# Three reorderings in a one-core language-model tower: the embedding attention, the gate's last two quads, the experts' bias product

**Profiler page.** The page is one execution under the profiler, slowest core; times in us unless marked ns, Lnnn a source line. Parts: engine busy times, 40 slices in busy tenths (PEclk is TensorE's granted clock), DMA queues, the critical chain, the costliest instruction groups (busy, mean ns, idle before and its releaser), DMA issues. The chain is left out here.

```text
span 870.3 us, 20449 instructions
## 1 busy us (share of the span) xinstructions
PE 713.8 (82%) x7740; PEld 481.8 (55%) x7740; DVE 602.0 (69%) x857; ACT 353.0 (41%) x561; POOL 446.8 (51%) x249
## 2 busy tenths in 40 slices
PE   3577769886999999999999999985899769977774
PEld 3365534445777777777777777764677423322231
DVE  3578738888999999999999999992577521000014
ACT  2356624443455555455554444543455321210000
POOL 1579600003999999999999999992112100000000
PEclk9789989998999999999999999996999959868775
DMA  5100000000001010000000000003920279999977
GB/s 112 49 2 0 1 1 0 0 0 14 8 14 38 14 36 12 6 12 12 12 12 9 9 12 12 14 14 83 404 59 2 74 313 374 418 413 421 413 318 248
DMA packets 49212, 86.34 MB, mean 99 GB/s; under 512 B 5553, under 2 KB 32753, under 8 KB 49169
## 3 DMA queue, kind: packets, MB, share of 16 engines
q1 hardware_dynamic: 45616, 83.33, 26.2%
q10 hardware_dynamic: 3552, 2.43, 0.9%
HBM read 76.31 MB, written 9.44 MB: 99 GB/s over the span
## 5 line engine op out<-in xcount | busy, mean ns | idle before, releaser
L896 POOL TENSOR_TENSOR read<-state,q_pos 128x1024 f32<-128x1024 f32 x128 | 300.4, 2365 | 28.7 <-DVE state L1005 22.4
L1005 DVE TENSOR_TENSOR_SCAN state<-fac,ps_up 128x1024 f32<-128x1024 f32 x128 | 290.0, 2277 | 8.6 <-ACT fac L940 8.6
L940 ACT ACTIVATE fac<-ps_xf 128x1016 f32<-128x1016 f32 x128 | 130.2, 1018 | 176.3 <-PE ps_xf L1039 159.9
L1039 PEld LDWEIGHTS ps_xf<-hot,xtab 64*128 64x128 f32 x2048 | 125.4, 188 | 58.0 <-ACT fac L940 43.8
L1039 PE MATMUL ps_xf<-hot,xtab 64*128 64x128 f32 x2048 | 148.4, 284 | 11.0 <-ACT fac L940 8.9
L1039 PE MATMUL ps_up<-hot,utab 64*128 64x128 f32 x2048 | 139.9, 276 | 19.5 <-DVE state L1005 19.5
L1039 PEld LDWEIGHTS ps_up<-hot,utab 64*128 64x128 f32 x2048 | 126.4, 189 | 25.1 <-issue 17.8
L905 POOL TENSOR_TENSOR utab<-tab 128x1024 f32 (+1 forms) x32 | 64.5, 2015 | 94.5 <-SPq L85 94.5
L1084 PE MATMUL ps_o<-read,sel 128*32 128x256 f32 x1024 | 82.7, 395 | 3.7 <-POOL read L896 3.7
L1635 DVE COPY h_t<-ps_ht 128x512 f32<-128x512 f32 x16 | 10.5, 687 | 79.9 <-PE ps_ht L1664 79.8
L995 DVE TENSOR_TENSOR xtab<-tab,ps_k 128x1024 f32<-128x1024 f32 x64 | 59.5, 929 | 1.5 <-PE ps_k L1031 1.5
(11 more groups left out here) (200 smaller groups left out, 981.9 us busy)
## 6 DMA issues: line engine op xcount, KB each, us to landing
w_sb<-in_L_ffn_w SPq DMA_DIRECT2D x32, 2048.0 KB, 20.1
rec_out<-osb SPq DMA_DIRECT2D x128, 32.0 KB, 1.5
ao<-rec_out SPq DMA_DIRECT2D x8, 512.0 KB, 4.1
out_dram<-h SPq DMA_DIRECT2D x8, 256.0 KB, 2.5
out_dram<-h ACTq DMA_DIRECT2D x8, 256.0 KB, 3.1
tok<-in_x SPq DMA_DIRECT2D x2, 512.0 KB, 10.8
exp_out<-eo SPq DMA_DIRECT2D x8, 128.0 KB, 18.5
oq<-exp_out SPq DMA_DIRECT2D x8, 128.0 KB, 3.0
```

Of the source, the lines that this page charges most:

```text
L896: nc.gpsimd.tensor_tensor(read[n % 2][:], state[n % 4][:].rearrange("p (b i t) -> p b i t", b=2, i=IB), q_pos[x.s][:, :, x.k].unsqueeze(2) ...
L940: nc.scalar.activation(fac[n % 2][:].rearrange("p (n t) -> p n t", t=T)[:, :, 1:], ps_x[:].rearrange("p (n t) -> p n t", t=T)[:, :, 1:], A ...
L1005: nc.vector.tensor_tensor_scan(state[n % 4][:], fac[n % 2][:], ps_u[n % 2][:], 0.0, ALU.mult, ALU.add)\
L1039: last = nc.tensor.matmul(dst[:, b * 512 + col * T:b * 512 + (col + 1) * T], stationary[rows], pos[rows], start=True, stop=True)
```

**Timings so far.**

| what | value |
|---|---|
| median of 3 runs (lowest, highest) | 870.27 us (868.08, 873.67) |
| profiled execution | 872.05 us, span 870.3 us, mean TensorE clock 0.918 |
| first block, to the second's first instruction | 0 to 29.58 us |
| last two quads of the gate part | 690.3 to 710.45 us |
| experts, 740 to 850 us | 392 GB/s, DMA engines busy 0.97 of the time, TensorE 84.12 us of 110 |
| issue to landing, Wq, Wk | 3.2 us, 3.6 us (issued at 0.81 and 1.30 us) |
| issue to landing, tokens | 10.8 us (two loads, first issued at 1.81 us) |
| expert weights | 32 loads of 2,048 KB |

**Reference program.**

```python
emb = emb_W.T[x] + emb_b                                  # (32, 128, 256)
q, k, v = (heads(emb @ W.T + b) for W, b in qkv)          # 16 heads of 16
ctx = softmax(q @ k.T / sqrt(16)) @ v
h = layernorm2d(ctx @ Wo.T + bo + emb)
h = h + recurrent_attention(layernorm(h))                 # a scan over 128 steps
x2 = layernorm(h)
probs = softmax(x2 @ gate_w.T + gate_b, axis=tokens)
vals, idx = top_k(probs per expert, 8)                    # 32 experts
merged = einsum('bked,bke->bed', x2[idx], vals)
o = gelu(concat(merged, 1) @ w1) ; o = concat(o, 1) @ w2  # w1 (32, 257, 1024), w2 (32, 1025, 256)
out = h + scatter_add(idx, o * vals)
```

**Modification.** In the first block, `start` moves from the end of SyncE's program to the head of TensorE's. TensorE's first wait is for the identity alone. The pairing of sequences changes from neighbours to `r` and `r + 16`, so that the tokens of one partition are contiguous in the load; the final store has the matching order. Evicting `q` moves from VectorE to ScalarE; the keys' bias and head mask become one instruction, and the orders of ScalarE, VectorE and TensorE in the block change. In the gate part's last block, VectorE and TensorE get an order of their own; ScalarE's, GpSimd's and SyncE's stay. In the experts, the bias product moves behind the weights' products, so that `l1` rises without it, and ScalarE signals `mq` and `sel` apart. VectorE's and GpSimd's ordering semaphores are now shared by all blocks.

```diff
@@ first block, SyncE
-                src = a["x"].rearrange("(r s) t -> s r t", s=2)[s]
-                sp.dma_start(tok[s * C:(s + 1) * C], src.partition_broadcast(C)).then_inc(ld_x, 16)
+                src = a["x"].rearrange("(s r) t -> s (r t)", s=2)[s]
+                sp.dma_start(tok[s * C:(s + 1) * C].rearrange("p r t -> p (r t)"), src.partition_broadcast(C))\
+                    .then_inc(ld_x, 16)
...
-            m["start"](sp)
@@ first block, ScalarE
             for n in range(2):
                 copy_weights(n)
+            act.wait_ge(bq_ok, START + 1)
+            act.wait_ge(q_mm, START + 1)
+            for k in range(KT):
+                last = nc.scalar.activation(q_t[:, k], ps[4][:, k * P:(k + 1) * P], ACT.Identity,
+                                            bias=bq_s[:, k:k + 1], scale=float(D) ** -0.5)
+            last.then_inc(q_ok, 1)
+            copy_weights(2)
             act.wait_ge(c1_ok, START + 1)
             nc.scalar.activation(cnt1[:], cnt1[:], ACT.Ln).then_inc(ln_ok, 1)
-            for n in range(2, 4):
-                copy_weights(n)
+            copy_weights(3)
@@ first block, VectorE
+            def keys(k):
+                nc.vector.scalar_tensor_tensor(k_heads[:, k], ps[1][:, k * C:(k + 1) * C].unsqueeze(1)
+                                               .broadcast_to([P, GB, C]), bqk[:, 1, k:k + 1],
+                                               col_head[:].unsqueeze(2).broadcast_to([P, GB, C]), ALU.add, ALU.mult)\
+                    .then_inc(k_ok, 1)
...
+            keys(0)
             dve.wait_ge(ln_ok, START + 1)
...
+            keys(1)
@@ first block, TensorE
-            pe.wait_ge(masks, START + 1)
+            m["start"](pe)
+            pe.wait_ge(id_ok, START + 1)
@@ gate part, last block, VectorE
+            h2_statistics(QUADS - 1)
+            softmax_input(QUADS - 2)
+            normalise_h2(QUADS - 1)
+            pick(QUADS - 2)
+            softmax_input(QUADS - 1)
+            pick(QUADS - 1)
@@ gate part, last block, TensorE
+            transpose_x2(QUADS - 2)
+            merge(QUADS - 3)
+            logits(QUADS - 2)
+            transpose_sums(QUADS - 3)
+            transpose_x2(QUADS - 1)
+            transpose_picks(QUADS - 2)
+            logits(QUADS - 1)
+            merge(QUADS - 2)
+            transpose_sums(QUADS - 2)
+            transpose_picks(QUADS - 1)
+            merge(QUADS - 1)
+            transpose_sums(QUADS - 1)
@@ experts, TensorE, first_layer
-                for n in range(2):
-                    cols = slice(n * 512, (n + 1) * 512)
-                    nc.tensor.matmul(ps_1[s][:, cols], sel[s][:].rearrange("x j b -> x (j b)"), b1[:, cols],
-                                     start=True, stop=False, skip_group_check=True)
                 for k in range(KT):
                     pe.wait_ge(w1_ld[s][k], START + 16 * i + 16)
...
                     last.then_inc(l1[s], 1)
+                pe.wait_ge(sel_ok, START + 2 * i + s + 1)
+                for n in range(2):
+                    cols = slice(n * 512, (n + 1) * 512)
+                    last = nc.tensor.matmul(ps_1[s][:, cols], sel[s][:].rearrange("x j b -> x (j b)"), b1[:, cols],
+                                            start=False, stop=True, skip_group_check=True)
+                last.then_inc(h1_mm, 1)
@@ combine
-        dst = out.rearrange("(q p s) t e -> q s t p e", s=2, p=2)
+        dst = out.rearrange("(s q p) t e -> q s t p e", s=2, p=2)
```

More of the change, by code:

```diff
@@ L86, in start @@
             fresh.clear()
-        m = {"start": start}
+        m = {"start": start, "vch": Chain(nc.vector, sem("v_chain")), "pch": Chain(nc.gpsimd, sem("p_chain"))}
         m["rec_out"] = nc.dram_tensor("rec_out", [B, E, T], F32, kind="Internal").ap()
@@ L169, in token_attention @@
     bqk = sb("bqk", [P, 2, KT])
+    bq_s = sb("bq_s", [P, KT])
     bv_b, bo_b = sb("bv_b", [P, E]), sb("bo_b", [P, E])
@@ L194, in token_attention, with weights @@
         ld_e, ld_bq, ld_bv, ld_x = (sem(n) for n in ("ld_e", "ld_bq", "ld_bv", "ld_x"))
-        masks, w_tp, w_cp = sem("masks"), sem("w_tp"), sem("w_cp")
+        id_ok, bq_ok, masks, w_tp, w_cp = (sem(n) for n in ("id_ok", "bq_ok", "masks", "w_tp", "w_cp"))
         emb_ok, q_mm, q_ok, k_ok = (sem(n) for n in ("emb_ok", "q_mm", "q_ok", "k_ok"))
         s_mm, e_tp, c_dg, c_mm, c1_ok, ln_ok = (sem(n) for n in ("s_mm", "e_tp", "c_dg", "c_mm", "c1_ok", "ln_ok"))
-        vch = sem("v_chain0")
+        def weights(eng, n):
+            w = ("L0_tok_Wq", "L0_tok_Wk", "L0_tok_Wv", "L0_tok_Wo")[n]
+            eng.dma_start(w_nat[:, n], a[w].rearrange("(k p) i -> p k i", p=P)).then_inc(ld_w[n], 16)
         @block.sync
         def _(sp):
-            def weights(n):
-                w = ("L0_tok_Wq", "L0_tok_Wk", "L0_tok_Wv", "L0_tok_Wo")[n]
-                sp.dma_start(w_nat[:, n], a[w].rearrange("(k p) i -> p k i", p=P)).then_inc(ld_w[n], 16)
             for n in range(2):
-                weights(n)
+                weights(sp, n)
             for s in range(2):
-                src = a["x"].rearrange("(r s) t -> s r t", s=2)[s]
-                sp.dma_start(tok[s * C:(s + 1) * C], src.partition_broadcast(C)).then_inc(ld_x, 16)
+                src = a["x"].rearrange("(s r) t -> s (r t)", s=2)[s]
+                sp.dma_start(tok[s * C:(s + 1) * C].rearrange("p r t -> p (r t)"), src.partition_broadcast(C))\
+                    .then_inc(ld_x, 16)
             for n in range(2, 4):
-                weights(n)
-            m["start"](sp)
+                weights(sp, n)
         @block.scalar
@@ L227, in copy_weights, with copy_scores @@
                 nc.scalar.copy(w_t[:, n], ps[n][:].rearrange("p (k o) -> p k o", k=KT)).then_inc(w_cp, 1)
+            def copy_scores(k):
+                act.wait_ge(s_mm, START + k + 1)
+                nc.scalar.copy(score[:, k * GB:(k + 1) * GB], ps[k][:].rearrange("p (h c) -> p h c", c=C))
             for n in range(2):
                 copy_weights(n)
+            act.wait_ge(bq_ok, START + 1)
[5 more added lines that the diff above has]
+            copy_weights(2)
             act.wait_ge(c1_ok, START + 1)
             nc.scalar.activation(cnt1[:], cnt1[:], ACT.Ln).then_inc(ln_ok, 1)
-            for n in range(2, 4):
-                copy_weights(n)
+            copy_weights(3)
             act.wait_ge(ln_ok, START + 1)
             nc.scalar.preload_act_table(ACT.Exp)
+            copy_scores(0)
             for k in range(2):
@@ L240, in _ @@
                 nc.scalar.copy(logc[:, k * PAIRS // 2:(k + 1) * PAIRS // 2], ps[6 + k][:].rearrange("p (r c) -> p r c", c=C))
-            for k in range(KT):
-                act.wait_ge(s_mm, START + k + 1)
-                nc.scalar.copy(score[:, k * GB:(k + 1) * GB], ps[k][:].rearrange("p (h c) -> p h c", c=C))
+            copy_scores(1)
         @block.gpsimd
         def _(pool):
-            pch = Chain(pool, sem("p_chain0"))
+            pch = m["pch"]
             pch.link(nc.gpsimd.memset(ident[:], 0.0))
-            pch.link(nc.gpsimd.affine_select(out=ident[:], in_=ident[:], compare_op=ALU.not_equal, fill=1.0,
-                                             base=0, pattern=[[-1, P]], channel_multiplier=1))
+            nc.gpsimd.affine_select(out=ident[:], in_=ident[:], compare_op=ALU.not_equal, fill=1.0, base=0,
+                                    pattern=[[-1, P]], channel_multiplier=1).then_inc(id_ok, 1)
             for s in range(2):
@@ L273, in _ @@
                 pch.link(nc.gpsimd.tensor_copy(m["sel"][:, q].rearrange("p (h q) -> p h q", q=4)[:, :, q], col_head[:]))
+            pool.wait_ge(ld_bq, START + 32)
+            nc.gpsimd.tensor_scalar(bq_s[:], bqk[:, 0], float(D) ** -0.5, None, ALU.mult).then_inc(bq_ok, 1)
         @block.vector
         def _(dve):
-            ch = Chain(dve, vch)
+            ch = m["vch"]
             dve.wait_ge(ld_e, START + 32)
@@ L290, in _ @@
             ch.link(nc.vector.tensor_scalar(absent[:], cnt[:], 1.0, 0.0, ALU.subtract, ALU.min))
+            def keys(k):
[3 more added lines that the diff above has]
+                    .then_inc(k_ok, 1)
+            dve.wait_ge(ld_bq, START + 32)
+            dve.wait_ge(q_mm, START + 1)
+            keys(0)
             dve.wait_ge(ln_ok, START + 1)
@@ L337, in _ @@
                 for ki in range(KT):
-                    last = nc.tensor.matmul(ps[4][:, 2 * P + ko * C:2 * P + (ko + 1) * C],
+                    last = nc.tensor.matmul(ps[1][:, ko * C:(ko + 1) * C],
                                             w_t[:, 1, ki, ko * P:(ko + 1) * P], emb_t[:, ki, 0:C],
@@ L341, in _, with scores @@
             last.then_inc(q_mm, 1)
[L342 to L350, removed]
+            def scores(k):
                 pe.wait_ge(k_ok, START + k + 1)
@@ L353, in _ @@
                                  start=True, stop=True).then_inc(s_mm, 1)
+            for n in range(2, 4):
+                transpose_weights(n)
             pe.wait_ge(w_cp, START + 3)
```

(35 more changed lines are left out.)

2 lines of the change are left out of this document (1 added, 1 removed).

**Estimate beforehand.** The prediction took the first block as bound by a chain of latencies and the experts by DMA, 0.97 busy. Gains of 8.5 + 0.7 + 3.9 = 13.1 us gave 857.2 us, range 853 to 862 us.

**After the run.** Run time went down by 1.2%.

The changed kernel takes 859.11 us, median of 4 runs (856.96 to 861.66), beside 870.39 us (868.08 to 873.67) before: a ratio of 0.9876, 95% interval 0.9852 to 0.9900, about 11.3 us faster. Measured again on another occasion, median of 5 runs, it took 859.76 us, ratio 0.9865 (0.9845 to 0.9885). The first profiled execution after took 861.66 us with a span of 859.9 us.

A forecast was written before the change was run, and what follows sets the result against it.

The forecast's parts named there:

- First block, forecast 8.5 us: First block, a chain of latencies: the second block was to start near 21 us instead of 29.58, 8.5 us less.
- Its two terms: First block: token load landing at 8 to 9 us, count ending near 12.5; the steps behind it adding about 8.
- the contiguous load: First block: the token load, awaited until 15.12 us before, was taken to land at 8 to 9 us.
- What follows the load: First block: after the count's end near 12.5 us, logarithm, diagonal, product, copy and interleaved keys add about 8 us.
- The early start: Head of the first block: TensorE begins near 4.2 us instead of 9.09, its products of q and k done near 11.
- Experts, forecast 3.9 us: Experts, bound by DMA: with the bias product behind, first buffer release and whole weight stream come about 3.9 us earlier.
- The slack of TensorE: Experts: the bias delays each second layer by 2 to 3.5 us, which TensorE's waits for weights should absorb.
- Gate's last block, forecast 0.7 us: Gate's last block: last transposes start near 696.4 instead of 698.89 us, but ScalarE's order holds the last exponential; 0.7 us gained.

**Why the prediction was right, and which of its terms was not.**

The forecast was 857.2 us, from three gains of 8.5, 0.7 and 3.9 us; measured were 859.11 us and 11.3 us of gain. The main cause of the outcome is the first block. In three profiles with the old one the second block began at 27.98 to 29.58 us, mean 28.85; in seven with the new one unaltered at 21.79 to 22.71, mean 22.21: 6.6 us of the 11.3. With the first block changed alone the kernel took 865.21 us against 869.78, 4.5 us less by the ratio, and with only the old token rows put back the changed kernel lost 2.9 of its gain by the ratios.

- **First block, forecast 8.5 us, measured 6.6.** The mechanism was right: a chain from the token load through count, logarithm and products. Its two terms were both mis-sized, in opposite directions, and that they made up for each other in part is luck. I took the contiguous load to land at 8 to 9 us, and the comparison that waits for it starts at 11.6 to 12.2. The forecast left the load 6 to 7 us from its first issue; it takes 8.1 to 8.5 us from issue to landing, instead of 9.7 to 10.8 with the old rows. I blamed the weights that share the engines. With Wv and Wo held back until the tokens had landed, the comparison came only 0.2 to 0.7 us earlier, and with the bias loads held back too it still started at 10.67 us. What is left is the load's own time or that of Wq and Wk ahead of it, which weren't moved. Whether it is the source row that goes to 64 partitions wasn't tried either.
- **What follows the load.** From the comparison to the second block the forecast allowed 12 to 13 us, and it takes 10.2 to 10.9, where the old order takes 14.3 to 14.6. Before, TensorE waited 3.26 us for the logarithms' diagonal with scores and value table still to do, and its four products took 3.78 us; after, other products fill that time, and the four take 1.96. By the means of these profiles 2.6 us of the 6.6 lie ahead of the comparison and 4.1 behind it.
- **Rows or order.** With the old rows of 512 bytes put back in the changed kernel the second block began at 25.95 us, which gives the rows 3.7 us of the 6.6 and the new order with the early start the rest; by the start of the comparison in the profiles above, the rows' part is nearer 2.6. The early start alone gave no gain (second block at 28.17 us, 872.01 us in all). The forecast opened with it. That the new order needs it is likely, since its products would otherwise begin 4.1 to 4.6 us later, but the new order without it was not tried.
- **A part of the miss is the starting point.** The forecast counted from 29.58 us, the latest of the three old profiles, and their mean is 0.7 us earlier.
- **Experts, forecast 3.9 us, measured 3.7.** From the first copy of the operands to the first reload of weights the old order takes 7.58 to 8.08 us and the new one 3.91 to 4.20. With the bias moved alone the kernel took 864.86 us against 869.78. The stretch from that reload to the last eviction is 130.3 us before and after in the two first profiles, at 394 GB/s. The slack of TensorE did absorb the later bias, as said.
- **Gate's last block, forecast 0.7 us, about 1.0 measured** in the profiles (19.55 to 20.26 us with the old orders, mean 20.0; 18.98 to 19.16 with the new). The reason given for so little was right: the last exponential was held by ScalarE's untouched order. Put ahead of the copies it made the block 17.56 us long. In device time the orders' part is not shown: alone they gave a ratio of 1.0017 (0.9999 to 1.0034), and with them taken back the changed kernel had 0.9882 (0.9848 to 0.9916) beside 0.9865 (0.9845 to 0.9885).
- **What the forecast left out:** the stretches that the change leaves alone, which differ between executions by more than its smaller terms. TensorE's clock falls in the idle gap at the head of the second and third block and returns sooner or later: the second block took 80.8 to 83.9 us with either first block. Where the gate part begins the clock falls a second time in some executions, and the stretch is then up to 1.6 us longer. The experts' stream takes 128.6 to 130.5 us, for a reason that wasn't looked for. Two profiles of the changed kernel have spans of 859.9 and 856.0 us.

6.6 + 1.0 + 3.7 is 11.3 us, by stretches of many profiles, and that is what the device time shows. That it fits to the tenth is chance. Timed alone, by their ratios, the three parts gained 4.5 and 3.7 us and lost 1.5, in all 6.7 us. The 4.6 us to the whole are a little more than the intervals together allow (an estimate from their widths: some 4 us), and what makes them stays open. The ordering semaphores that all blocks now share are in none of the three parts and weren't timed alone; no stretch of the profiles shows a gain from them.

**What to carry to other kernels.**

Where a stream of transfers bounds a stage, look at what stands ahead of the first release of a buffer: work that can go behind it moves the whole stream by its length, and costs nothing as long as the engine waits for data later. An early start may gain nothing by itself, as here; find the load that the chain waits for last, then shorten what follows it. After a reordering on two engines, see whether the third one's unchanged order now holds the chain, and judge changes near 1 us by the length of their stretch in several profiles, not by one pair of spans.

**What the runs showed of the hardware.**

- TensorE's granted clock fell from 1.00 to 0.50 within an idle gap of some 7 us between two blocks, and came back about 17 us after the fall in one execution and 10 us after it in another of the same program; the second block took 83.8 and 81.0 us. Seven products of 128x512 in the gap kept it at 1.00, and with six more in the next block's gaps the kernel gained 3.0 us by the ratios though TensorE did more work (with ScalarE's exponential moved ahead as well, 4.4 us, clear of the noise). "TensorE: Matmul & The Clock Gate" in the Trainium skill (Part 1: The HAM clock gate) puts the cost of the ramp below 1% of a typical kernel's span; 3.0 of 859.8 us is 0.35%, and agrees.
- Where the gate part begins, the clock returned to 1.00 and in six of fourteen profiles fell again for some 3 us; the stretch from the recurrence's start to the gate's last block then took 491.8 to 492.6 us instead of 490.9.
- In the first block the profile gives a granted clock of 1.00, yet the same four products of 128x512 took a median of 1,057 ns each in the kernel before and 592 ns in the changed one. The durations are the safer sign there.
- A load that spreads two source rows of 8 KB over 64 partitions each, 1 MB in all, took 7.4 us to land with only two weights just ahead of it and 8.1 to 8.5 us with weights and biases beside it; with rows of 512 bytes it took 9.7 to 11.0 us.
